# A vision tower on eight cores: the expert bias of six chunks chosen by VectorE and GpSimd instead of by a TensorE product

## The chip, the cores and the metric

One program runs on 8 cores of a Trainium2 chip, each core on two of the 16 images; the cores exchange nothing. The metric is the device time of one execution in microseconds, that of the slowest core. A profile shows the span, from the first to the last instruction of a core, which is shorter than this time. The engines are TensorE (PE, with its weight loads as PEld), VectorE (DVE), ScalarE (ACT), GpSimd (POOL) and SyncE (SP), which issues most of the transfers.

## The reference

A patch embedding, a differential attention, a low-rank feed-forward layer, a causal attention and a mixture-of-experts layer follow each other, each behind a layer norm and added to its input. The change is in the last layer:

```python
logits = x @ W_router                      # x: tokens x 256, 4 experts
expert_idx = jnp.argmax(logits, axis=-1)
h = jnp.einsum('th,ehi->tei', x, W1) + b1  # b1: 4 x 1024
h = jax.nn.gelu(h, approximate=False)
onehot = jax.nn.one_hot(expert_idx, E, dtype=x.dtype)
intermediate = jnp.einsum('te,tei->ti', onehot, h)
y = intermediate @ Wo + bo + x             # then a layer norm
```

So each token needs, for each of the 1024 inner features, the bias b1 of the one expert that the router chose for it.

## The kernel before, in words

A core holds T = 76 tokens (two images of 38) as columns: features lie on the 128 partitions. The 1024 inner features are FC = 8 chunks of 128. The program is written by hand: each engine has its own list of instructions, in the order given, and semaphores (`ev[...]`) hold an engine until another has finished. An engine never passes over an instruction that waits.

In the expert layer the one-hot rows `oh` are spread over all partitions by a product into PSUM bank 0 (line 563), and VectorE multiplies the normalised tokens by them for each of the four experts, into `xm` (line 976). The product `up(f)` (line 612) then adds all four experts for chunk f: eight matrix products (four experts, two halves of 256 features), of which all but the chosen expert's are with zeros. Chunk 0 goes another way (`up_all`, line 553, then `picked`, lines 993 to 995).

The bias: the four experts' b1 rows lie in `b1_part` as three bf16 parts (BP = 3), 96 rows in all. `ohT` (line 981) holds for each of the eight chunks the one-hot columns times a mask of the chunk's rows. For the first six chunks (FB = 6) one product of 456 columns into bank 3 (line 626, behind chunk 1) gives b1 of each token's expert, and ScalarE copies it to `b1_tok` (line 750). VectorE adds `b1_tok[f]` to chunk f's product into `up_b1` (`add_b1`, line 988; chunk 0 at line 998), and ScalarE applies Gelu (line 758). For chunks 6 and 7 a product of 76 columns adds the bias in PSUM (line 617), and Gelu reads PSUM.

TensorE's order in this stretch is up(1), the bias product, up(2), up(3), ... up(7). Between them lie the products `down(f, c)` (line 579), which need Gelu's result of chunk f and wait for it in TensorE's own list. Where they stand is written out by hand: `down(1, 0)` stands behind the second of the eight products of up(3), `down(0, 0)` behind the sixth, `down(2, 0)` behind the fourth of up(4). ScalarE works through the chunks in the order 1, 0, 2, 3, ... 7 (`FF_ORDER`). up(f) for f above 3 reuses a PSUM bank and waits for the Gelu of chunk f - 3. Two transposes of `h3b` (line 588) stand in up(5).

GpSimd's last instruction before the change is the power for `rstd3` (line 1108). The constant table `const` is one transfer on SP's queue, behind the three of the patches and ahead of all the weights (lines 265 to 282).

Of the kernel before, what the change touches and what calls it, by code (L numbers as in the profile page):

```python
# [17 lines left out]
BF16 = mybir.dt.bfloat16  # L18
ALU = mybir.AluOpType
ACT = mybir.ActivationFunctionType  # L20
# [3 lines left out]
P = 128  # L24
# [6 lines left out]
T = GB * S  # L31
# [17 lines left out]
NX, FF = 4, 1024  # L49
FC = FF // P  # L50
BP = 3
FB = 6
BR = BP * NX * FC
# [13 lines left out]

CONSTS = {"ident": P, "lam": 4 * D0, "lnwb": 2, "hmask": HR, "vmask": KT * D1,
          "vones": KT, "causal": S, "rowsel": P, "blk": H0 // EC, "bo": EC, "beta": EC,
          "tie": NX, "fmask": FC}  # L70

def tower_kernel(nc, embed, rows_sel, const, wqkv, w0, wl1, wr, b1, w1, wo2, gamma, out):
    with ExitStack() as ctx:
        def sb(name, shape, dt=F32):
            return ctx.enter_context(nc.sbuf_tensor(name, shape, dt))
# [5 lines left out]
        bank = [psum[:, i, :] for i in range(8)]  # L82
# [7 lines left out]
        part, at = {}, 0  # L90
        for name, width in CONSTS.items():
            part[name] = const_sb[:, at:at + width]
            at += width
        ident, blk, tie, fmask = part["ident"], part["blk"], part["tie"], part["fmask"][0:BR]
        lam_sb = part["lam"].rearrange("p (a b d) -> p a b d", a=2, b=2)
        hmask, vmask, vones = part["hmask"], part["vmask"][0:KR], part["vones"][0:KR]
        wqkv_sb = sb("wqkv_sb", [P, 3, EC, E])
# [99 lines left out]
        lcand = sb("lcand", [P, NX])  # L197
        oh = sb("oh", [P, NX], BF16)
        oh_rows = sb("oh_rows", [P, BR], BF16)
        ohT = sb("ohT", [BR, FC, T], BF16)  # L200
        b1_part = sb("b1_part", [BR, P], BF16)
        b1_rest = sb("b1_rest", [BR, P])
        b1_tok = sb("b1_tok", [P, FB, T])
        up_b1 = sb("up_b1", [P, FB, T])
        ohb = sb("ohb", [P, NX, T])
        picked = sb("picked", [P, NX, T])
        xbo = sb("xbo", [P, EC, T])
        h3b = sb("h3b", [P, EC, T])
# [24 lines left out]
            hc2_ready xn1_ready sq2_clear sq2_ready var2_done rstd2_ready r2b_done rmask_ready vscale_done vscale_ready  # L233
            q1_done k1_done q1_copied hc2_repeated km_ready v1_done v1_copied vb0_ready vb1_ready vb_ones keysel_ready s1_done s1_sub p1_ready pt_done pt_act pt_dve
            pv_done on_ready ot_done ot_copied wo1_done hc3_ready sq3_ready var3_done var3_ready rstd3_ready
            r3b_done b1_ready logit_done oh_ready oh_rows_ready ohb_done ohb_ready unpicked_done b1_done up_b1_ready b1_tok_ready ohT_done ohT_ready xn3_ready xm_ready up_done ff_ready
            mean_done xbo_ready y_done h3b_ready h3_turned h3_rows_ready y_ready key0_done query0_done key1_done query1_done eps_set std1_ready std2_ready std4_ready mean4_ready""".split()
        ev = {n: sem(n) for n in names}

# [47 lines left out]
        def _(pe):  # L288
            mm = nc.tensor.matmul

            def wait(name, n=1):
                pe.wait_ge(ev[name], n)
# [44 lines left out]
            for c in range(PC):  # L337
                if c in TOK_LOADS:
                    pe.wait_ge(d_embed[TOK_LOADS.index(c)], 16)
                for j in range(EC):  # L340
                    last = mm(h0[j], patches_sb[:, c, :], tok_w_sb[:, c, j * P:(j + 1) * P], start=(c == 0), stop=(c == PC - 1))  # L341
# [33 lines left out]
            for k, d in enumerate(dims):  # L375
                if d == POOL_DIMS:
                    wait("prod0_dve")
                elif d < POOL_DIMS and d % DIMS_A_STEP == 0:
                    wait("prod0_pool", d // DIMS_A_STEP + 1)
                last = mm(s0[:, 0], ident[0:T, 0:T], prod0[0:T, d].rearrange("p n m -> p (n m)"), start=(k == 0),  # L380
                          stop=(k == D0 - 1))
# [9 lines left out]
            for j in range(EC):  # L391
                for c in range(EC):
                    last = mm(bank[3][:, j:j + 1], wo0[:, c, j * P:(j + 1) * P], lnwb_s[:, 1:2],
                              start=(c == 0), stop=(c == EC - 1))
# [10 lines left out]
            for k, (m, name, n) in enumerate(terms):  # L405
                wait(name, n)
                for c in range(EC):
                    last = mm(bank[4 + c][:, 0:T], prodv[0:T, m, c * P:(c + 1) * P], ident[0:T, 0:T],  # L408
                              start=(k == 0), stop=(k == len(terms) - 1), is_transpose=True)
            last.then_inc(ev["at_done"], 1)  # L410
            n = H0 // EC
# [4 lines left out]
            last = mm(bank[6][0:T, 0:H0], ident[0:T, 0:T], eps_n[0:T, :], start=False, stop=True, skip_group_check=True)  # L416
# [25 lines left out]
            for c in range(EC):  # L442
                for r in range(RG):
                    mm(bank[4 * c + r][:, 0:HR * S], rowsel_b[:, :],
                       causal_b[:, :].unsqueeze(1).to_broadcast([S, HR, S]), start=True, stop=False,
                       skip_group_check=True)
# [41 lines left out]
            for b in range(GB):  # L488
                last = mm(value_scale[:, b:b + 1],
                          keysel[0:TH, b, :, :].rearrange("p j k -> p (j k)"),  # L490
                          rstd2[0:TH, :], start=True, stop=True)
# [6 lines left out]
            for g in range(KC):  # L498
# [6 lines left out]
                n = KR if g < KC - 1 else S  # L505
                i = (g >= PT0) + (g >= PT1)
                at = (g - (0, PT0, PT1)[i]) * P
                last = nc.tensor.transpose(turned[i][0:n, at:at + P], flat[:, g * KR:g * KR + n], ident[:, :])
# [5 lines left out]
            for g in range(KC):  # L514
# [4 lines left out]
                n = KR if g < KC - 1 else S  # L519
                for b in range(GB):  # L520
                    rows_ = slice(b * HALF, (b + 1) * HALF)
                    last = mm(mixed[g // MG][rows_, g % MG * VW:(g % MG + 1) * VW], pT[0:n, g, rows_], vb[0:n, b, g, :],
                              start=True, stop=True)
# [15 lines left out]
            for c in range(EC):  # L539
                wait("hc3_ready", c + 1)  # L540
                last = mm(bank[3][0:T, 0:NX], hc3T[:, c, :], wr_sb[:, c, :], start=(c == 0), stop=(c == EC - 1))
# [3 lines left out]
                last = mm(bank[6][0:T, 16:17], sq3[:, c, :], mean_col[:, :], start=(c == 0), stop=(c == EC - 1))  # L545
# [16 lines left out]
            for e in range(NX):  # L562
                last = mm(bank[0][:, e * T:(e + 1) * T], oh[0:T, e:e + 1].to_broadcast([T, P]), ident_b[0:T, 0:T],
                          start=True, stop=True)
# [36 lines left out]
            def up(f):  # L601
                o = up_bank[f % len(up_bank)]
                if f > len(up_bank):
                    wait("ff_ready", FF_ORDER.index(f - len(up_bank)) + 1)
                if f % 2 == 0:
                    pe.wait_ge(d_w1[f // 2], 16)
                for k in range(NX * EC):
                    e, c = k // EC, k % EC
                    if f == 1 and c == 0:
                        wait("xm_ready", e + 1)  # L610
                    n = T if (f, k) in down_behind or (f, k) in turned_behind or k == NX * EC - 1 else TP
                    last = mm(o[:, 0:n], w1_sb[:, f, c * NX + e, :], xm[:, e, c, 0:n], start=(k == 0),  # L612
                              stop=(k == NX * EC - 1), skip_group_check=True)
                    if k == NX * EC - 1:
                        last.then_inc(ev["up_done"], 1)
                    if k == 0 and f >= FB:
                        mm(o[:, 0:T], b1_part[:, :], ohT[:, f, :], start=False, stop=False, skip_group_check=True)
                    if (f, k) in down_behind:
                        down(*down_behind[f, k])
                    if (f, k) in turned_behind:  # L620
                        h3_turned(turned_behind[f, k])
                if f == 1:

                    wait("ohT_ready")
                    wait("b1_ready")
                    mm(bank[3][:, 0:FB * T], b1_part[:, :], ohT[:, 0:FB, :].rearrange("p f n -> p (f n)"), start=True,
                       stop=True).then_inc(ev["b1_done"], 1)

            for f in range(1, FC):
                up(f)  # L630
# [7 lines left out]
        def _(act):  # L638
            fn = nc.scalar.activation
            count = [0]  # L640

            def wait(name, n=1):
                act.wait_ge(ev[name], n)
# [47 lines left out]
            a = psum[:, 4:4 + EC, 0:T]  # L691
# [3 lines left out]
            n = H0 // EC  # L695
# [13 lines left out]
            for c in range(EC):  # L709
                wait("hc2_ready", c + 1)  # L710
                last = fn(sq2[:, c, :].rearrange("p (b k) -> p b k", b=GB)[:, :, 0:S],
                          hc2T[:, c, 0:T].rearrange("p (b k) -> p b k", b=GB), ACT.Square)
            last.then_inc(ev["sq2_ready"], 1)
            for c in range(EC):
                last = fn(hc2T_rep[:, c, :, :, :], hc2T[:, c, 0:T].rearrange("p (b k) -> p b k", b=GB).unsqueeze(2)
                          .to_broadcast([P, GB, KT, S]), ACT.Copy)
# [14 lines left out]
            for c in range(EC):  # L731
                wait("s1_sub", c + 1)
                x = prob[:, c * H1 // EC:(c + 1) * H1 // EC, :]
# [12 lines left out]
            fn(junk[:, 0:1], expo[:, 0:1], ACT.Gelu)  # L746
            wait("xm_ready", NX)
            fn(ohb[:, :, :], bank[0][:, 0:NX * T].rearrange("p (e n) -> p e n", e=NX), ACT.Copy).then_inc(ev["ohb_ready"], 1)
            wait("b1_done")
            fn(b1_tok[:, :, :], bank[3][:, 0:FB * T].rearrange("p (f n) -> p f n", f=FB), ACT.Copy).then_inc(ev["b1_tok_ready"], 1)  # L750
            for f in FF_ORDER:
                if f < FB:
                    wait("up_b1_ready", FF_ORDER.index(f) + 1)
                    x = up_b1[:, f, :]
                else:
                    wait("up_done", f)
                    x = up_bank[f % len(up_bank)][:, 0:T]
# [9 lines left out]
        def _(dve):  # L767
            tt, ts, red = nc.vector.tensor_tensor, nc.vector.tensor_scalar, nc.vector.tensor_reduce
            stt = nc.vector.scalar_tensor_tensor
            count = [0]  # L770

            def wait(name, n=1):
                dve.wait_ge(ev[name], n)
# [6 lines left out]
            def need(n):  # L780
                dve.wait_ge(s_dve, n)
# [75 lines left out]
            for m0, m1 in ((0, 2), (2, 4), (4, NV)):  # L857
                n = m1 - m0
# [116 lines left out]
            for e in range(NX):  # L975
# [2 lines left out]

            wait("ohT_done")  # L980
            tt(ohT[:, :, :], bank[3][0:BR, 0:T].unsqueeze(1).to_broadcast([BR, FC, T]),
               fmask.unsqueeze(2).to_broadcast([BR, FC, T]), ALU.mult).then_inc(ev["ohT_ready"], 1)

            def add_b1(f):

                wait("b1_tok_ready")
                wait("up_done", f)
                tt(up_b1[:, f, :], up_bank[f % len(up_bank)][:, 0:T], b1_tok[:, f, :], ALU.add).then_inc(ev["up_b1_ready"], 1)  # L988

            wait("unpicked_done")
            wait("ohb_ready")
            step(tt(picked[:, :, :], bank[5][:, 0:NX * T].rearrange("p (e n) -> p e n", e=NX), ohb[:, :, :], ALU.mult))
            step(red(up_b1[:, 0, :], picked[:, :, :].rearrange("p e n -> p n e"), AX, ALU.add))
            scaled = mark(tt(up_b1[:, 0, :], up_b1[:, 0, :], bank[6][:, 32:32 + T], ALU.mult))
            add_b1(1)
            need(scaled)
            tt(up_b1[:, 0, :], up_b1[:, 0, :], b1_tok[:, 0, :], ALU.add).then_inc(ev["up_b1_ready"], 1)
            add_b1(2)
            add_b1(3)  # L1000
# [107 lines left out]
            power(rstd3[0:T, :], var3[0:T, :], expo[0:T, 0:1]).then_inc(ev["rstd3_ready"], 1)  # L1108

# [84 lines left out]
```

## Time and profile before

| | us |
|---|---|
| median of 3 runs (lowest to highest) | 63.2 (62.56 to 65.66) |
| the profiled execution, its time | 63.14 |
| its span, core 0, the slowest | 61.3 |
| spans of the eight cores | 59.9 to 61.3 |
| TensorE busy in the span of core 0 | 53.5 (87%) |
| VectorE, ScalarE, GpSimd busy | 27.3, 22.7, 12.7 |

### The profile page before, as it was taken

How to read it: one execution, taken by the hardware profiler on the slowest of the kernel's cores; microseconds unless marked ns; L12 is line 12 of the kernel's file. 1: busy time of each engine (PE TensorE's matmuls, PEld its weight loads, DVE VectorE, ACT ScalarE, POOL GpSimd, SP SyncE). 2: the span in 40 equal slices, each digit the busy share in tenths (PEclk: the TensorE clock that was granted, in tenths of full speed). 3: DMA queues.
4: the chain of work that ended last, by engine and by line, in shares of the span. 5: the costliest groups of instructions: out<-in, count | busy, mean ns of one | idle time of the engine just before them, and what ended most of it. 6: DMA issues, size and time to landing. Idle time of an engine off the chain costs nothing.

```text
span 61.3 us, 1251 instructions; the slowest of 8 cores (59.9 to 61.3 us)
## 1 busy us (share of the span) xinstructions
PE 53.5 (87%) x480; PEld 47.2 (77%) x480; DVE 27.3 (45%) x97; ACT 22.7 (37%) x64; POOL 12.7 (21%) x37
## 2 busy tenths in 40 slices
PE   4999359898999799999999999999999999999400
PEld 3786339588896677879868869999999999999300
DVE  1000004949969624156979753689511511000650
ACT  2600000457479453337919233902610110132900
POOL 6920007639408960000004000300000000000000
PEclk9999999999999999999999999999999999999999
DMA  0799999998999999899951000000000000000001
GB/s 0 219 236 220 257 296 320 312 315 298 245 326 305 396 353 337 300 342 332 348 215 49 0 0 0 0 0 11 0 0 0 0 0 0 0 11 0 0 0 54
DMA packets 2550, 9.34 MB, mean 152 GB/s; under 512 B 452, under 2 KB 880, under 8 KB 1776
## 3 DMA queue, kind: packets, MB, share of 16 engines
q1 hardware_dynamic: 2480, 9.19, 48.1%
q8 instruction: 4, 0.07, 0.4%
q10 hardware_dynamic: 64, 0.06, 0.3%
q14 instruction: 2, 0.02, 0.1%
HBM read 9.17 MB, written 0.08 MB: 151 GB/s over the span
## 4 chain that ended last, share of the span: by engine, by line
PE 64%; DVE 14%; DMA 12%; ACT 2%; issue 2%; SPq 1%; DVEq 0%; ACTq 0%
PE psum L612 20%; DMA embed_sb<-in_embed 12%; PE psum L310 8%; PE psum L579 5%; PE psum L301 4%; PE psum L553 3%; PE psum L466 3%; PE psum L319 3%; PE psum L408 2%; DVE prod L838 2%; DVE psum L840 2%; PE psum L326 2%; PE psum L341 2%; PE psum L363 2%; SPq L267 1%
## 5 line engine op out<-in xcount | busy, mean ns | idle before, releaser
L612 PE MATMUL psum<-wide,w_sb 128*128 128x128 f32 (+1 forms) x112 | 14.6, 270 | 0.0
L612 PEld LDWEIGHTS psum<-wide,w_sb 128*128 128x128 f32 x112 | 14.0, 192 | 0.0
L301 PE MATMUL psum<-still 128*128 128x256 bf16 x50 | 8.2, 311 | 0.9 <-POOL still L1045 0.9
L301 PEld LDWEIGHTS psum<-still 128*128 128x128 bf16 x50 | 5.5, 115 | 2.0 <-POOL still L1045 0.9
L579 PE MATMUL psum<-wo_sb,wide 128*76 128x128 f32 x32 | 5.9, 274 | 0.0
L341 PE MATMUL psum<-embed_sb 128*76 128x128 f32 x24 | 3.2, 278 | 1.9 <-DMA embed_sb<-in_embed 1.9
L804 DVE BATCH_NORM_STATS2 stats<-psum 76x6 f32<-76x128 f32 x2 | 0.5, 295 | 8.8 <-PE psum L341 8.8
L341 PEld LDWEIGHTS psum<-embed_sb 128*76 128x76 f32 x24 | 2.6, 147 | 2.3 <-DMA embed_sb<-in_embed 2.3
L758 ACT ACTIVATE wide<-up_b 128x76 f32<-128x76 f32 x6 | 1.5, 264 | 7.0 <-DVE up_b L988 7.0
L988 DVE TENSOR_TENSOR up_b<-psum,b_tok 128x76 f32<-128x76 f32 x5 | 1.2, 238 | 6.4 <-PE psum L612 6.1
L669 ACT ACTIVATE hc0T<-psum 128x76 f32<-128x76 f32 x2 | 0.4, 233 | 9.0 <-PE psum L354 9.0
L310 PE MATMUL psum<-wide,wl_sb 128*128 128x128 f32 x24 | 3.6, 284 | 0.0
L579 PEld LDWEIGHTS psum<-wo_sb,wide 128*76 128x76 f32 x32 | 3.5, 148 | 0.0
L363 PE MATMUL psum<-wqkv_sb,hc0T 128*76 128x128 f32 (+1 forms) x20 | 3.0, 296 | 0.2 <-ACT hc0T L669 0.2
L310 PEld LDWEIGHTS psum<-wide,wl_sb 128*128 128x128 f32 x24 | 3.1, 191 | 0.1
L1012 DVE BATCH_NORM_STATS2 stats<-psum 76x6 f32<-76x128 f32 x2 | 0.5, 295 | 5.2 <-PE psum L579 5.2
L1104 POOL TENSOR_TENSOR vb<-v,const_sb 114x240 f32<-114x240 f32 x1 | 0.6, 617 | 10.2 <-ACT v L730 10.2
L310 PE MATMUL psum<-wide,w_sb 128*128 128x128 f32 x16 | 2.6, 295 | 0.0
L363 PEld LDWEIGHTS psum<-wqkv_sb,hc0T 128*76 128x76 f32 x20 | 2.2, 147 | 0.5 <-issue 0.3
L380 PEld LDWEIGHTS psum<-prod,const_sb 76*76 76x76 f32 x32 | 2.3, 148 | 0.4 <-DVE prod L832 0.4
L380 PE MATMUL psum<-prod,const_sb 76*76 76x64 f32 x32 | 2.4, 234 | 0.2 <-DVE prod L832 0.2
L1043 POOL TENSOR_TENSOR rstd<-var,expo 76x2 f32<-76x2 f32 (+1 forms) x2 | 1.3, 662 | 5.8 <-DVE var L962 5.3
(198 smaller groups left out, 101.5 us busy)
## 6 DMA issues: line engine op xcount, KB each, us to landing
w_sb<-in_w SPq DMA_DIRECT2D x4, 1024.0 KB, 18.6
wl_sb<-in_wl SPq DMA_DIRECT2D x1, 1024.0 KB, 10.6
wo_sb<-in_wo SPq DMA_DIRECT2D x1, 1024.0 KB, 14.7
embed_sb<-in_embed SPq DMA_DIRECT2D x3, 332.0 KB, 6.0
wqkv_sb<-in_wqkv SPq DMA_DIRECT2D x3, 256.0 KB, 6.1
w_sb<-in_w SPq DMA_DIRECT2D x1, 640.0 KB, 8.3
const_sb<-in_const SPq DMA_DIRECT2D x1, 217.5 KB, 5.7
out<-y SPq DMA_DIRECT2D x1, 80.0 KB, 1.7
```

Source lines behind the costliest of these rows:

```text
L301: mm(o, still[:, :].to_broadcast([P, P]), still[:, :].to_broadcast([P, WARM]), start=not started, stop=not started, skip_group_check=True)
L310: last = mm(dst[j], w[:, c, j * P:(j + 1) * P], x[:, c, :], start=(c == 0), stop=(c == EC - 1))
L319: last = mm(bank[7][:, 0:TP], neg_row_means[:, c:c + 1].to_broadcast([P, P]), x(c), start=False, stop=(stop and c == EC - 1))
L341: last = mm(h0[j], patches_sb[:, c, :], tok_w_sb[:, c, j * P:(j + 1) * P], start=(c == 0), stop=(c == PC - 1))
L363: last = mm(o, hc0T[:, c, :], wqkv_sb[:, i, c, cols], start=(c == 0), stop=(c == EC - 1))
L380: last = mm(s0[:, 0], ident[0:T, 0:T], prod0[0:T, d].rearrange("p n m -> p (n m)"), start=(k == 0), stop=(k == D0 - 1))
L466: last = mm(value_rows[b], keys, wv1[:, c, :], start=(c == 0), stop=(c == EC - 1))
L553: last = mm(unpicked[:, e, :], w1_sb[:, 0, c * NX + e, :], hc3T[:, c, :], start=(c == 0), stop=(c == EC - 1))
L579: last = mm(y_out[c], hT[:, f, 0:T], wo2_sb[:, f, c * P:(c + 1) * P], start=(f == 1), stop=(f == FC - 1), skip_group_check=True)
L612: last = mm(o[:, 0:n], w1_sb[:, f, c * NX + e, :], xm[:, e, c, 0:n], start=(k == 0), stop=(k == NX * EC - 1), skip_group_check=True)
L758: fn(hT[:, f, 0:T], x, ACT.Gelu).then_inc(ev["ff_ready"], 1)
L1043: return tt(dst, x, exponents, ALU.pow)
```

## The change

For chunks 0 to 5 the bias is no longer a product. The constant table gets b1 turned, `b1t`, with 4 values for each of the 8 chunks on every partition. Out of it and of `ohb` (the one-hot rows on all partitions, which ScalarE copies from PSUM at line 748) the token's bias is the sum over experts of `ohb[e] * b1t[f, e]`, in fp32. VectorE works it out for chunk 1, ahead of `picked`, in four dependent instructions; GpSimd for chunk 0, then for 2 and 3, then for 4 and 5, with three dependent instructions each. The product of line 626 and the copy of line 750 go; `ohT` keeps the last two chunks, and TensorE's waits for it move from chunk 1 to chunk 6.

```diff
-        ohT = sb("ohT", [BR, FC, T], BF16)
+        ohT = sb("ohT", [BR, FC - FB, T], BF16)
+        picked_b1 = sb("picked_b1", [P, NX, 2, T])
...
+                    if k == 0 and f == FB:
+                        wait("ohT_ready")
+                        wait("b1_ready")
                     if k == 0 and f >= FB:
-                        mm(o[:, 0:T], b1_part[:, :], ohT[:, f, :], start=False, stop=False, skip_group_check=True)
+                        mm(o[:, 0:T], b1_part[:, :], ohT[:, f - FB, :], start=False, stop=False, skip_group_check=True)
...
-                if f == 1:
-                    wait("ohT_ready")
-                    wait("b1_ready")
-                    mm(bank[3][:, 0:FB * T], b1_part[:, :], ohT[:, 0:FB, :].rearrange("p f n -> p (f n)"), start=True,
-                       stop=True).then_inc(ev["b1_done"], 1)
...
-            wait("b1_done")
-            fn(b1_tok[:, :, :], bank[3][:, 0:FB * T].rearrange("p (f n) -> p f n", f=FB), ACT.Copy).then_inc(ev["b1_tok_ready"], 1)
...
-            tt(ohT[:, :, :], bank[3][0:BR, 0:T].unsqueeze(1).to_broadcast([BR, FC, T]),
-               fmask.unsqueeze(2).to_broadcast([BR, FC, T]), ALU.mult).then_inc(ev["ohT_ready"], 1)
+            tt(ohT[:, :, :], bank[3][0:BR, 0:T].unsqueeze(1).to_broadcast([BR, FC - FB, T]),
+               fmask[:, FB:FC].unsqueeze(2).to_broadcast([BR, FC - FB, T]), ALU.mult).then_inc(ev["ohT_ready"], 1)
             def add_b1(f):
-                wait("b1_tok_ready")
+                wait("b1_one_ready" if f == 1 else "b1_tok_ready", {0: 1, 1: 1, 2: 2, 3: 2, 4: 3, 5: 3}[f])
                 wait("up_done", f)
...
+            wait("ohb_ready")
+            step(ts(b1_tok[:, 1, :], ohb[:, 0, :], b1t[:, 1, 0:1], None, ALU.mult))
+            for e in range(1, NX):
+                last = stt(out=b1_tok[:, 1, :], in0=ohb[:, e, :], scalar=b1t[:, 1, e:e + 1], in1=b1_tok[:, 1, :], op0=ALU.mult,
+                           op1=ALU.add)
+                if e < NX - 1:
+                    step(last)
+            last.then_inc(ev["b1_one_ready"], 1)
             wait("unpicked_done")
-            wait("ohb_ready")
...
             add_b1(1)
             need(scaled)
+            wait("b1_tok_ready", 1)
...
+            wait("ohb_ready")
+            for f0, f1 in ((0, 1), (2, 4), (4, 6)):
+                n = f1 - f0
+                x = picked_b1[:, :, 0:n, :]
+                step(tt(x, ohb[:, :, :].unsqueeze(2).to_broadcast([P, NX, n, T]),
+                        b1t[:, f0:f1, :].rearrange("p f e -> p e f").unsqueeze(3).to_broadcast([P, NX, n, T]), ALU.mult))
+                step(tt(x[:, 0:2], x[:, 0:2], x[:, 2:4], ALU.add))
+                tt(b1_tok[:, f0:f1, :], x[:, 0], x[:, 1], ALU.add).then_inc(ev["b1_tok_ready"], 1)
+                wait("b1_tok_ready", {1: 1, 4: 2, 6: 3}[f1])
...
+        "b1t": a(L1_ffn_b1).reshape(NX, FC, P).transpose(2, 1, 0),
```

`step` gives an instruction a semaphore of its own engine and waits for it, so the next one starts when this one has finished. The last block of added lines is GpSimd's.

## Rows read from the trace of the kernel before

**Rows 1.** The chain in order of time: start us, us, what; core 0.
```profile
11.73 0.14 issue
...
36.11 0.33 PE psum L530
...
42.93 0.20 PE psum L626
...
45.32 0.22 PE psum L579 x2
...
56.94 0.23 PE psum L579 x2
```

**Rows 2.** Timeline, 41 to 46 us, core 0: start us, us, engine, line, instruction.
```profile
41.32 0.78 DVE L981 TENSOR_TENSOR ohT<-psum,const_sb 96x608 bf16<-96x608 f32 x1
41.44 0.42 ACT L748 ACTIVATE ohb<-psum 128x304 f32<-128x304 f32 x1 [1.65 <-DVE wide L976]
42.02 0.46 DVE L993 TENSOR_TENSOR picked<-psum,ohb 128x304 f32<-128x304 f32 x1
42.52 0.67 DVE L994 TENSOR_REDUCE up_b<-picked 128x76 f32<-128x304 f32 x1
...
43.21 0.23 DVE L995 TENSOR_TENSOR up_b<-up_b,psum 128x76 f32<-128x76 f32 x1
...
44.98 0.24 DVE L988 TENSOR_TENSOR up_b<-psum,b_tok 128x76 f32<-128x76 f32 x1 [0.85 <-PE psum L612]
...
45.25 0.27 ACT L758 ACTIVATE wide<-up_b 128x76 f32<-128x76 f32 x1 [0.81 <-DVE up_b L988]
```

**Rows 3.** Groups by line and shape: busy us, mean ns of one | idle before.
```profile
L902 DVE TENSOR_SCALAR wl_sb<-wl_sb,nm_o 128x256 f32<-128x256 f32 x2 | 0.6, 350 | 0.0
L809 DVE TENSOR_SCALAR hc<-psum,mean 76x128 f32<-76x128 f32 x2 | 0.6, 343 | 0.0
L877 DVE SCALAR_TENSOR_TENSOR wide<-aT_sb,lnwb_s,psum 128x76 f32<-128x76 f32 x2 | 0.5, 288 | 0.8 <-PE psum L421 0.8
L817 DVE TENSOR_TENSOR lam_p<-const_sb 128x32 f32<-128x32 f32 x1 | 0.2, 175 | 0.0
...
L1080 POOL TENSOR_TENSOR w_sb<-w_sb 128x512 f32<-128x512 f32 x1 | 1.3, 1272 | 0.0
```

**Rows 4.** Timelines of GpSimd and of VectorE about 20 us, core 0.
```profile
18.61 1.80 POOL L1085 TENSOR_TENSOR prodv<-amix,v 76x256 f32<-76x256 f32 x3 [2.63 <-DVE amix L852]
20.36 0.29 POOL L1092 CAST b_part<-b_sb 96x128 bf16<-96x128 f32 x1
20.73 0.42 POOL L1094 TENSOR_TENSOR b_rest<-b_sb,b_part 96x128 f32<-96x128 f32 x1
...
20.11 0.33 DVE L863 TENSOR_TENSOR sums_both<-sums 76x8 f32<-76x8 f32 x1
```

**Rows 5.** Timeline about 13.3 us, core 0: both released by ScalarE's line 675.
```profile
13.32 0.73 POOL L1075 TENSOR_TENSOR prod<-qk 76x320 f32<-76x320 f32 x1 [1.08 <-ACT qk L675]
13.35 0.55 DVE L832 TENSOR_TENSOR prod<-psum,qk 76x384 f32<-76x384 f32 x1 [0.87 <-ACT qk L675]
```

**Rows 6.** Timeline, 48 to 50 us, core 0: weight loads of down(2, 0) and h3b.
```profile
48.03 0.22 PEld L579 LDWEIGHTS psum<-wo_sb,wide 128*76 128x76 f32 x2
...
49.68 0.16 PEld L588 LDWEIGHTS psum<-const_sb,h3b 128*76 128x76 f32 x1
```

**Rows 7.** Line 863, shortest (core 5) and longest (core 4): ns min/median/max.
```profile
L863 DVE TENSOR_TENSOR sums_both<-sums x1: 331/331/331, 19.7 to 19.7; 76x8 f32<-76x8 f32 x1
...
L863 DVE TENSOR_TENSOR sums_both<-sums x1: 336/336/336, 18.7 to 18.7; 76x8 f32<-76x8 f32 x1
```

**Rows 8.** Timeline about 10.4 us, core 2.
```profile
10.41 0.50 POOL L1064 COPY keysel<-const_sb 128x114 f32<-128x114 f32 x2
10.46 0.27 DVE L817 TENSOR_TENSOR lam_p<-const_sb 128x32 f32<-128x32 f32 x1
```

**Rows 9.** DMA issues: out<-in, engine, KB each, us to landing.
```profile
const_sb<-in_const SPq DMA_DIRECT2D x1, 217.5 KB, 5.7
```

More of the change, by code:

```diff
@@ L69 @@
           "vones": KT, "causal": S, "rowsel": P, "blk": H0 // EC, "bo": EC, "beta": EC,
-          "tie": NX, "fmask": FC}
+          "tie": NX, "fmask": FC, "b1t": FC * NX}
 def tower_kernel(nc, embed, rows_sel, const, wqkv, w0, wl1, wr, b1, w1, wo2, gamma, out):
@@ L94, in tower_kernel @@
         ident, blk, tie, fmask = part["ident"], part["blk"], part["tie"], part["fmask"][0:BR]
+        b1t = part["b1t"].rearrange("p (f e) -> p f e", f=FC)
         lam_sb = part["lam"].rearrange("p (a b d) -> p a b d", a=2, b=2)
@@ L235, in tower_kernel @@
             pv_done on_ready ot_done ot_copied wo1_done hc3_ready sq3_ready var3_done var3_ready rstd3_ready
-            r3b_done b1_ready logit_done oh_ready oh_rows_ready ohb_done ohb_ready unpicked_done b1_done up_b1_ready b1_tok_ready ohT_done ohT_ready xn3_ready xm_ready up_done ff_ready
-            mean_done xbo_ready y_done h3b_ready h3_turned h3_rows_ready y_ready key0_done query0_done key1_done query1_done eps_set std1_ready std2_ready std4_ready mean4_ready""".split()
+            r3b_done b1_ready logit_done oh_ready oh_rows_ready ohb_done ohb_ready unpicked_done up_b1_ready b1_tok_ready ohT_done ohT_ready xn3_ready xm_ready up_done ff_ready
+            mean_done xbo_ready y_done h3b_ready h3_turned h3_rows_ready y_ready key0_done query0_done key1_done query1_done eps_set std1_ready std2_ready std4_ready mean4_ready b1_one_ready""".split()
         ev = {n: sem(n) for n in names}
```

## The prediction

> **What bounds the kernel now.** I read the chain of waits in order of time first. From the product at 36.11 us to the last one, which starts at 56.94 us, every piece of it is a TensorE product [rows 1]; after that come the last normalisation and the store. So in the stretch that the change touches only two things can move the end: TensorE gets less to do, or it has to wait. The bias product of line 626 is one of these pieces: 0.20 us at 42.93 us [rows 1]. Then I read the timeline of VectorE and ScalarE behind the one-hot rows: what must be done before TensorE meets its next wait, that of down(1, 0), whose product is the piece at 45.32 us [rows 1, 2]. It needs the Gelu of chunk 1, so up_b1[1], so b1_tok[1].
>
> **Removed.** The product of line 626 is on the path: -0.20 us [rows 1]. ScalarE's copy of line 750 is off it: ScalarE has nothing else to do then. The ohT product shrinks from 96x608 (0.78 us [rows 2]) to 96x152 and so costs less than the 0.46 us of picked with its 304 columns [rows 2]. VectorE starts it at 41.32 us and is free by 41.78 us, before ohb, which ScalarE finishes at 41.44 + 0.42 = 41.86 us [rows 2]. That gain ends in the wait for ohb. The two waits moved to chunk 6 stand where both semaphores are long up: nothing.
>
> **Added on VectorE.** Before picked there are now one tensor_scalar and three scalar_tensor_tensor of 128x76, each behind the one before it. The nearest rows: 288 ns for the latter at 128x76 [rows 3]. For the former, with its scalar in a column, 343 ns for 128 columns out of PSUM and 350 ns for 256 from SBUF to SBUF [rows 3]: twice the columns in the same time. Between 76 columns (288 ns) and 128 (343 ns), both out of PSUM, a column costs (343 - 288) / 52 = 1.06 ns and nothing but the start 0.21 us. The second form, which is the one added, then costs half of it a column (0.21 + 256 x 0.00053 = 0.35 us), and 0.25 us for 76. With a gap of 0.035 us between dependent instructions (picked ends at 42.48 us, its sum starts at 42.52 us [rows 2]; three such gaps), undisturbed: 0.25 + 3 x 0.29 + 3 x 0.035 = 1.23 us, from 41.9 to E = 43.13 us, E being the end of b1_tok[1].
>
> **From E to TensorE.** Picked starts 0.08 us before its forerunner ends (42.02 us against 41.32 + 0.78 = 42.10 us), and the stretch from its start to the end of line 995 is 43.44 - 42.02 = 1.42 us [rows 2]. Add_b1(1) overlaps likewise and takes 0.24 us: E + 1.50 us. Gelu starts 0.03 us behind and takes 0.27 us [rows 2]: E + 1.80 us. From ScalarE's end to TensorE's product the trace shows 0.14 us [rows 1]: E + 1.94 us. Without line 626 TensorE would start down(1, 0) at 45.12 us. So E up to 43.18 us costs nothing, and each microsecond later costs one. Undisturbed, E = 43.13 us just fits: -0.20 us in all. The wait stands in TensorE's own queue: all later up and down products are behind it.
>
> **Added on GpSimd.** Nothing is queued behind this work, which starts on the same semaphore. Products and sums cost, by three 76x256 in 1.80 us and one 76x320 in 0.73 us, 0.70 us for 304 columns and 1.31 us for 608 [rows 4, 5]; by 96x128 in 0.42 us and 128x512 in 1272 ns, 0.81 and 1.48 us [rows 3, 4]. The forms (one input spread, one not) lie between, so I take 0.75 and 1.40 us for products, and from the second line 0.81, 0.48 and 0.31 us for the sums over 304, 152 and 76 columns; 0.08 us between dependent ones (20.36 + 0.29 to 20.73 us [rows 4]). Chunk 0: product 41.9 to 42.65 us, sums to 43.21 and 43.60 us. Chunks 2 and 3: product 43.68 to 45.08 us, sums to 45.97 and 46.53 us. Chunks 4 and 5: done at 49.46 us. TensorE loads for down(2, 0) at 48.03 us [rows 6]; add, Gelu and hand-over before it take about 0.72 us, so with the shift below b1_tok[2] may come at 47.63 us. It is hidden by 1.1 us.
>
> **What the two do to each other.** Here the trace speaks against the change. The tensor_tensor of line 863 has 8 columns and both inputs in SBUF. It started at 20.11 us inside GpSimd's third prodv product, took 0.33 us and ended at 20.44 us; GpSimd ended at 18.61 + 1.80 = 20.41 us [rows 4]. So it is on all eight cores, at 331 to 336 ns [rows 7]. Line 817, 32 columns, takes 175 ns on core 0 [rows 3] with its start ahead of GpSimd's; on core 2 it starts inside a copy of GpSimd's, takes 0.27 us and ends at 10.73 us; that copy is the first of two that take 0.50 us from 10.41 us [rows 8]. I read: an instruction of VectorE with two SBUF inputs waits out the GpSimd instruction that runs, ends 0.03 us behind it plus its own columns (0.1 us for 76), and gets its turn between two of GpSimd's. The three scalar_tensor_tensor have two SBUF inputs, ohb and b1_tok. Each meets one of GpSimd's instructions: the first ends at 42.75, the second at 43.31, the third at E = 43.70 us. That is 0.52 us past 43.18 us: a TensorE stall of 0.52 us at down(1, 0), net +0.32 us. Bounds: nothing waits, -0.20 us; GpSimd's first product starts behind the tensor_scalar instead of with it, E = 43.9 us, +0.5 us; GpSimd's prices by the lower or the upper line move E by 0.1 us.
>
> Further on, up_b1[0] and the xbo and h3b sums have two SBUF inputs too and lie beside GpSimd's later work. With one turn lost each, xbo and h3b wait to 48.2 and 49.1 us and h3b's last step ends at 49.4 us; its turn on TensorE loads at 49.68 us [rows 6], with the shift at 50.0 us. It fits; a turn more would add some 0.1 to 0.3 us.
>
> **The constant table** grows by 128 x 32 x 4 bytes = 16 KB over 217.5 KB, 7% of a transfer that lands in 5.7 us [rows 9]. The transfers behind it on SP's queue shift by at most 7% of that, 0.4 us if a busy queue were all it waits for; below, nothing. On the chain of waits no transfer of this queue ends last from its landing on, so I take nothing.
>
> **The sum** against the profiled execution's 63.14 us (span 61.3 us; the median of the runs shown is 63.2 us): 63.14 - 0.20 + 0.52 = 63.46, so 63.5 us.
>
> **The rivals.** (B) *The tensor_scalar waits as well.* If it too is held by GpSimd's first product, to 42.75 us, each later step slips by one GpSimd instruction, and the third scalar_tensor_tensor meets the 608-column product: E = 45.08 + 0.1 = 45.18 us, a stall of 2.0 us, net +1.8 us, 64.9 us: slower. It decides when GpSimd takes the first turn. For: released by the same ScalarE instruction, GpSimd started 0.03 us ahead of VectorE [rows 5]. Against: the tensor_scalar has one tensor input, and no row shows such a form held.
> The Trainium skill, SBUF — State Buffer, section Who interferes with whom, says that tensor_scalar with source and result in SBUF can take a mode that uses the port pair shared with GpSimd, and that whoever issues first then holds it for the whole instruction. By that rule (B) holds whenever GpSimd is first, and the sum is 64.9 instead of 63.5 us; no run here shows that form beside a streaming GpSimd instruction.
> (C) *No one waits.* E = 43.13 us and TensorE keeps the product's 0.20 us: 62.9 us. Against it stand lines 863 and 817.
> (D) *GpSimd becomes the bound.* If its work takes 1.4 times my price, b1_tok[2] comes at 41.9 + 1.4 x 4.63 = 48.4 us, 0.75 us past 47.63 us: 64.2 us. It decides above 1.24 times; the two price lines differ by 1.15 at most.
>
> **How the numbers follow.** Forecast (A) 0.45, (B) 0.35, (C) 0.15, (D) 0.05. (A) alone spans 63.3 to 63.9 us. Two per cent, about what a measurement of this kernel can tell from no change, is 1.26 us. (A), (C) and nearly all of (D) lie within: 0.63; (B) and the rest above: 0.35; faster by 2% would need more than all the work removed from the path: 0.02. The range, 62.8 to 65.1 us, takes in (C), (A), (D) and (B) up to 2.0 us net; some 0.1 is left out.
>
> **What would show it.** The changed profile should have no product of line 626; scalar_tensor_tensor on up to 128x76 of which each lasts 0.4 to 0.6 us instead of 0.29 us and ends just behind a GpSimd instruction; an idle TensorE of about half a microsecond before down(1, 0), released by ScalarE. A tensor_scalar of 0.25 us shows (A), one of 0.8 us and a third step of over 1 us (B), all at 0.29 us (C), a wait at down(2, 0) (D). The prediction is wrong if TensorE waits elsewhere, or if GpSimd's products cost outside 0.7 to 0.81 us and 1.31 to 1.48 us.

## The result, and the profile after

The changed kernel took 67.56 us (median of 6 executions, 67.37 to 70.75) where the kernel before took 63.34 us beside it: ratio 1.0718, 95% interval 1.0563 to 1.0872. Run again later (e11), it took 65.88 us over 63.05 us, ratio 1.0456 [1.0396, 1.0517]. It is slower, and its time lies above the predicted range (62.8 to 65.1 us) both times. In some executions of most kernels, the one before among them, single cores end 2 us or more late, most of them at a lower mean clock (in the profiles the lower clock from about 20 us on) and a few at full clock; ratios leave most of these out, and e11 and e12 show what is left without them.

The page of the profiled execution (67.54 us), core 5: span, busy time, and TensorE and its granted clock in 40 slices of 1.65 us.

```profile
span 65.8 us, 1262 instructions; the slowest of 8 cores (62.0 to 65.8 us)
...
PE 56.2 (85%) x479; PEld 49.4 (75%) x479; DVE 29.6 (45%) x101; ACT 22.0 (33%) x63; POOL 19.4 (29%) x46
...
PE   4988998999199799999999999999918999999600
...
PEclk9999999999998555599999999999999999999998
```

The hole near the end (1, then 8) is new: TensorE waits. The four slices of half clock in the middle lie ahead of the change. The view of the cores of the same execution says that the core shown is not the typical one:

```profile
core 0: 62.6 us, clock 1.000
core 1: 62.0 us, clock 1.000
core 2: 64.1 us, clock 0.973
core 3: 62.7 us, clock 1.000
core 4: 62.7 us, clock 1.000
core 5: 65.8 us, clock 0.944
core 6: 62.6 us, clock 0.992
core 7: 62.5 us, clock 0.992
```

Six cores at or near full clock need 62.0 to 62.7 us where the slowest before needed 61.3 us; core 2 has one more loss, core 5 another. So there are three parts to tell apart.

**The hole.** Timeline of core 5 from the end of `ohb` on (start us, us, engine, line, instruction; in brackets the idle time before and its releaser). These rows answer to [rows 2].

```profile
43.67 4.18 PE L614 MATMUL psum<-wide,w_sb 128*128 128x128 f32 x36
...
44.13 0.42 ACT L747 ACTIVATE ohb<-psum 128x304 f32<-128x304 f32 x1 [1.65 <-DVE wide L973]
44.58 0.80 DVE L989 TENSOR_SCALAR b_tok<-ohb,const_sb 128x76 f32<-128x76 f32 x1 [0.27 <-ACT ohb L747]
44.63 0.70 POOL L1120 TENSOR_TENSOR picked_b<-ohb,const_sb 128x304 f32<-128x304 f32 x1 [2.44 <-ACT ohb L747]
45.40 0.50 POOL L1122 TENSOR_TENSOR picked_b<-picked_b 128x152 f32<-128x152 f32 x1
45.42 2.30 DVE L991 SCALAR_TENSOR_TENSOR b_tok<-ohb,const_sb,b_tok 128x76 f32<-128x76 f32 x3
45.99 0.35 POOL L1123 TENSOR_TENSOR b_tok<-picked_b 128x76 f32<-128x76 f32 x1
46.41 1.22 POOL L1120 TENSOR_TENSOR picked_b<-ohb,const_sb 128x608 f32<-128x608 f32 x1
47.64 0.46 DVE L997 TENSOR_TENSOR picked<-psum,ohb 128x304 f32<-128x304 f32 x1
...
48.61 0.50 POOL L1123 TENSOR_TENSOR b_tok<-picked_b 128x152 f32<-128x152 f32 x1
...
48.99 0.23 DVE L985 TENSOR_TENSOR up_b<-psum,b_tok 128x76 f32<-128x76 f32 x1
...
49.25 0.58 ACT L755 ACTIVATE wide<-up_b 128x76 f32<-128x76 f32 x3 [4.70 <-DVE up_b L985]
...
49.57 0.44 PE L581 MATMUL psum<-wo_sb,wide 128*76 128x128 f32 x2 [1.72 <-ACT wide L755]
```

The tensor_scalar takes 0.80 us and ends at 45.38 us, 0.05 us behind GpSimd's first product (44.63 + 0.70 = 45.33 us). The three scalar_tensor_tensor take 2.30 us together (0.59, 0.39 and 1.26 us, with the gaps between them) and end at 47.72 us, 0.09 us behind the end of GpSimd's 608-column product (46.41 + 1.22 = 47.63 us). So E lies 3.17 us behind `ohb`, and down(1, 0) finds TensorE idle for 1.72 us. From the end of `ohb` to the end of TensorE's last product, the stretch that the change touches, it was 15.52 us before on all eight cores, and is 17.31 us on each core whose clock stays up: +1.79 us.

**The clock behind the hole.** Core 2 has the same hole, at 44.5 to 46.2 us, and then this (stretches of 3 us on core 2 and, below, on core 0: PE and PEld busy, with the number of instructions, DVE, ACT, POOL; granted clock; DMA share and GB/s):

```profile
43.00:46.00 3.00, 1.51 (x14) 1.36 (x13) 2.90 (x8) 0.10 (x1) 2.70 (x4) 1.00 0.00 0
...
47.00:50.00 3.00, 3.00 (x17) 3.00 (x16) 0.43 (x3) 0.16 (x1) 1.42 (x3) 0.50 0.00 0
...
47.00:50.00 3.00, 3.00 (x31) 3.00 (x31) 1.00 (x4) 0.27 (x1) 1.61 (x3) 1.00 0.00 0
```

After TensorE has stood idle for 1.71 us and worked again for 0.7 us, core 2's clock is at the lower of its two levels, 1.2 instead of 2.4 GHz, and 17 products run where core 0 runs 31. Its stretch is 18.93 us instead of 17.31: +1.62 us more. It falls on some of the cores only, but the metric is the slowest core.

**The early low clock** of core 5 (from 20.8 us on) is the third part. e1, e2, e11 and e12 ask whether the larger constant table brings it.

### The profile page after: what moved, and what is told of

Same layout as the page of the kernel before. It is cut to its first block, busy times and chain, and to the rows that moved or that the text cites. A ratio compares the mean times of both kernels' runs of the same rounds, so it can differ in the third digit from the quotient of the medians.

```text
span 65.8 us, 1262 instructions; the slowest of 8 cores (62.0 to 65.8 us)
## 1 busy us (share of the span) xinstructions
PE 56.2 (85%) x479; PEld 49.4 (75%) x479; DVE 29.6 (45%) x101; ACT 22.0 (33%) x63; POOL 19.4 (29%) x46
## 4 chain that ended last, share of the span: by engine, by line
PE 53%; DMA 20%; DVE 13%; ACT 4%; issue 3%; SPq 2%; DVEq 0%; ACTq 0%
DMA w_sb<-in_w 13%; PE psum L614 12%; PE psum L312 9%; DMA embed_sb<-in_embed 7%; PE psum L581 5%; PE psum L303 4%; DVE b_tok L991 3%; PE psum L321 3%; PE psum L468 3%; PE psum L410 2%; SPq L273 2%; PE psum L328 2%; ACT junk L653 2%; PE psum L395 2%; DVE wide L973 2%
## 5 line engine op out<-in xcount | busy, mean ns | idle before, releaser
L614 PEld LDWEIGHTS psum<-wide,w_sb 128*128 128x128 f32 x112 | 13.8, 192 | 0.0
L303 PE MATMUL psum<-still 128*128 128x256 bf16 x50 | 9.3, 341 | 0.9 <-POOL still L1050 0.9
L303 PEld LDWEIGHTS psum<-still 128*128 128x128 bf16 x50 | 6.0, 125 | 2.4 <-POOL still L1050 0.9
L1120 POOL TENSOR_TENSOR picked_b<-ohb,const_sb 128x608 f32<-128x608 f32 (+1 forms) x3 | 3.2, 1056 | 2.6 <-ACT ohb L747 2.4
L312 PE MATMUL psum<-wide,w_sb 128*128 128x128 f32 x16 | 3.6, 387 | 0.0
L312 PEld LDWEIGHTS psum<-wide,w_sb 128*128 128x128 f32 x16 | 3.2, 290 | 0.3 <-DVE wide L880 0.2
L653 ACT ACTIVATE junk<-w_sb 128x256 f32<-128x256 f32 x4 | 1.7, 414 | 3.1 <-DMA w_sb<-in_w 3.0
```

Source lines behind the costliest of these rows:

```text
L303: mm(o, still[:, :].to_broadcast([P, P]), still[:, :].to_broadcast([P, WARM]), start=not started, stop=not started, skip_group_check=True)
L312: last = mm(dst[j], w[:, c, j * P:(j + 1) * P], x[:, c, :], start=(c == 0), stop=(c == EC - 1))
L653: last = fn(junk[:, :], w[:, c, :], ACT.Copy, scale=-1.0 / E, accum_out=neg_means[:, c:c + 1])
L1120: step(tt(x, ohb[:, :, :].unsqueeze(2).to_broadcast([P, NX, n, T]), b1t[:, f0:f1, :].rearrange("p f e -> p e f").unsqueeze(3).to_broadcast ...
```

## The experiments

Three questions. Is the tensor_scalar held by GpSimd, and what decides it? Is the fall of the clock a consequence of the hole, or of the new work? Does the larger constant table bring the early low clock? Lines are those of the changed kernel where nothing else is said; a stretch is always from the end of `ohb` to the end of TensorE's last product.

**e3: the tensor_scalar alone reads PSUM** (bank 0, from which `ohb` is copied).

```diff
-            step(ts(b1_tok[:, 1, :], ohb[:, 0, :], b1t[:, 1, 0:1], None, ALU.mult))
+            step(ts(b1_tok[:, 1, :], bank[0][:, 0:T], b1t[:, 1, 0:1], None, ALU.mult))
```

> The changed kernel; only the first of VectorE's four instructions, the tensor_scalar, reads the one-hot row from PSUM bank 0 instead of its copy in SBUF. Theory B (the tensor_scalar was held by GpSimd's first product, and each later step slipped by one GpSimd instruction): tensor_scalar 0.29 us instead of 0.80 us, the third scalar_tensor_tensor ends behind GpSimd's second sum, 1.9 us behind ohb instead of 3.2 us, TensorE's stall at down(1, 0) falls from 1.72 to about 0.5 us, the stretch from ohb to TensorE's last product from 17.31 to about 16.0 us (before: 15.52 us). Rival (the tensor_scalar was long for another reason and the order of turns is no matter): the chain keeps its 3.2 us less 0.5 us.

Timeline of core 1:

```profile
41.54 0.30 DVE L989 TENSOR_SCALAR b_tok<-psum,const_sb 128x76 f32<-128x76 f32 x1 [0.27 <-ACT ohb L747]
41.58 0.70 POOL L1120 TENSOR_TENSOR picked_b<-ohb,const_sb 128x304 f32<-128x304 f32 x1 [2.45 <-ACT ohb L747]
41.87 1.51 DVE L991 SCALAR_TENSOR_TENSOR b_tok<-ohb,const_sb,b_tok 128x76 f32<-128x76 f32 x3
...
45.24 0.44 PE L581 MATMUL psum<-wo_sb,wide 128*76 128x128 f32 x2 [0.44 <-ACT wide L755]
```

With its source in PSUM the tensor_scalar runs through beside GpSimd's product, 0.30 us. The chain then meets GpSimd as forecast (A) said, E 1.88 us behind `ohb` (1.84 in the prediction). The stretch is 16.02 us, +0.50, and in the profiled execution no clock falls behind the 0.44 us of idle time. 65.40 us median of 4 (63.52 to 66.07), three of them with a core at a mean clock of 0.947 to 0.972; no ratio came of that.

**e4 and e8: all four instructions read PSUM** (e8 is e4 over more executions).

```diff
-            step(ts(b1_tok[:, 1, :], ohb[:, 0, :], b1t[:, 1, 0:1], None, ALU.mult))
+            step(ts(b1_tok[:, 1, :], bank[0][:, 0:T], b1t[:, 1, 0:1], None, ALU.mult))
...
-                last = stt(out=b1_tok[:, 1, :], in0=ohb[:, e, :], scalar=b1t[:, 1, e:e + 1], in1=b1_tok[:, 1, :], op0=ALU.mult,
+                last = stt(out=b1_tok[:, 1, :], in0=bank[0][:, e * T:(e + 1) * T], scalar=b1t[:, 1, e:e + 1], in1=b1_tok[:, 1, :], op0=ALU.mult,
```

> The changed kernel; all four instructions of VectorE's chain read the one-hot rows from PSUM bank 0, so none has two inputs in SBUF. Theory (only the two SBUF inputs bring the waiting): each of the three scalar_tensor_tensor 0.29 us, chain of 1.3 us behind ohb, no stall or up to 0.1 us at down(1, 0), stretch from ohb to TensorE's last product 15.3 to 15.5 us, time 63.0 to 63.4 us if nothing else is slower; still 65 to 66 us if theory T holds, since the table stays large. Rival (VectorE is slowed whatever it reads): chain 2 us or more, stall stays.

> The changed kernel with VectorE's chain out of PSUM once more, timed in more rounds: does it beat both kernels? The stretch from ohb to TensorE's last product was 15.46 us against 15.52 us before, so 0.06 us are left of the 0.20 us of the removed product. Both theories: the fast runs within 0.5% of the kernel before, 62.5 to 63.0 us.

Timeline of e8, core 1:

```profile
42.00 0.30 DVE L989 TENSOR_SCALAR b_tok<-psum,const_sb 128x76 f32<-128x76 f32 x1 [0.27 <-ACT ohb L747]
42.05 0.70 POOL L1120 TENSOR_TENSOR picked_b<-ohb,const_sb 128x304 f32<-128x304 f32 x1 [2.44 <-ACT ohb L747]
42.33 0.96 DVE L991 SCALAR_TENSOR_TENSOR b_tok<-psum,const_sb,b_tok 128x76 f32<-128x76 f32 x3
```

None of the four is held, the three scalar_tensor_tensor take 0.96 us instead of 2.30, the hole is gone, and the stretch is 15.46 to 15.48 us in both runs. e4: 65.87 us median of 4, lowest 62.95, no ratio. e8: 62.89 us of 12, ratio 0.9972 [0.9929, 1.0015]. So the same arithmetic costs nothing once VectorE has one input in PSUM. It wins nothing that can be measured either: of the product's 0.20 us only 0.05 come back. Two rows of the kernel before, core 0, beside the first row of the hole above, show where the rest stays:

```profile
42.97 2.35 PE L612 MATMUL psum<-wide,w_sb 128*128 128x128 f32 x20
45.15 0.39 PE L579 MATMUL psum<-wo_sb,wide 128*76 128x128 f32 x2
```

Counted from the end of `ohb`, the last product ahead of down(1, 0) ends at 45.32 - 41.86 = 3.46 us in the kernel before and at 47.85 - 44.55 = 3.30 us without line 626. So the removal gives some 0.15 us there, not 0.20. down(1, 0) started at 3.29 us and could now start at 3.14; it starts at 3.18 us, so Gelu of chunk 1 is still 0.04 us late. What the wait itself adds is told with the reasons below.

**e7: GpSimd starts behind VectorE's chain** instead of with it.

```diff
-            wait("ohb_ready")
+            wait("b1_one_ready")
```

> The changed kernel; GpSimd starts when VectorE's four instructions have finished instead of beside them. Theory (turns between the two): tensor_scalar 0.25 us and scalar_tensor_tensor 0.29 us each although they read the copy in SBUF, chain 1.26 us behind ohb, no stall at down(1, 0); GpSimd delivers b1_tok[2] 5.8 us behind ohb, a stall of some 0.3 us at down(2, 0): stretch 15.6 to 15.8 us, no fall of the clock, 63.4 to 63.6 us in the fast runs. Rival (VectorE's instructions are slow by their form, not by GpSimd): chain of 3 us, 17.3 us.

Timeline of core 1:

```profile
41.11 0.26 DVE L989 TENSOR_SCALAR b_tok<-ohb,const_sb 128x76 f32<-128x76 f32 x1 [0.27 <-ACT ohb L747]
41.40 0.96 DVE L991 SCALAR_TENSOR_TENSOR b_tok<-ohb,const_sb,b_tok 128x76 f32<-128x76 f32 x3
...
44.23 1.22 POOL L1120 TENSOR_TENSOR picked_b<-ohb,const_sb 128x608 f32<-128x608 f32 x1
...
44.26 1.28 DVE L1003 TENSOR_TENSOR up_b<-up_b,b_tok 128x76 f32<-128x76 f32 x1 [0.38 <-POOL b_tok L1123]
...
45.89 0.44 PE L581 MATMUL psum<-wo_sb,wide 128*76 128x128 f32 x2 [0.19 <-ACT wide L755]
```

The same instructions with the same SBUF operands take 0.26 and 0.96 us when GpSimd is silent. The hold moves on: L1003, up_b1[0] with two SBUF inputs, takes 1.28 us beside the 608-column product (0.23 in the changed kernel), and TensorE waits 0.19 us at down(0, 0), not at down(2, 0) as I had expected. Stretch 15.85 us; 63.09 us of 10, below the 63.4 to 63.6 us that I expected; ratio 1.0027 [0.9993, 1.0062].

**e9 and e10: who is first.** GpSimd fills one column (e9) or 256 (e10) ahead of its first product.

```diff
             wait("ohb_ready")
+            step(nc.gpsimd.memset(spare[:, 0:1], 0.0))
```

> The changed kernel; between the semaphore and its first product GpSimd fills one column of a spare tile with zeros, in sequence (0.10 us and a gap of some 0.06 us). In the changed kernel VectorE's tensor_scalar started 0.05 us ahead of GpSimd's product and was held for it all the same; here it is some 0.2 us ahead. If the first to start holds the other: tensor_scalar 0.25 us, product late by up to 0.1 us, stretch from ohb to TensorE's last product 16.0 to 16.3 us. If GpSimd wins whatever the order: tensor_scalar 0.8 us or more, stretch 17.3 us or more.

> The same with 256 columns (0.31 us): the tensor_scalar has finished when GpSimd's product starts. Theory of turns: tensor_scalar 0.25 us, then one GpSimd instruction for each of the three others, as with the tensor_scalar out of PSUM but 0.3 us later: stretch 16.2 to 16.4 us. Rival (GpSimd's product is no matter for the tensor_scalar): 0.8 us again.

Timeline of e9, core 1:

```profile
41.52 0.26 DVE L990 TENSOR_SCALAR b_tok<-ohb,const_sb 128x76 f32<-128x76 f32 x1 [0.27 <-ACT ohb L748]
41.82 1.71 DVE L992 SCALAR_TENSOR_TENSOR b_tok<-ohb,const_sb,b_tok 128x76 f32<-128x76 f32 x3
...
41.55 0.10 POOL L1118 MEMSET spare<- 128x1 f32 x1 [2.43 <-ACT ohb L748]
41.72 0.70 POOL L1122 TENSOR_TENSOR picked_b<-ohb,const_sb 128x304 f32<-128x304 f32 x1
```

and of e10, core 3:

```profile
41.58 0.39 DVE L990 TENSOR_SCALAR b_tok<-ohb,const_sb 128x76 f32<-128x76 f32 x1 [0.27 <-ACT ohb L748]
...
41.61 0.31 POOL L1118 MEMSET spare<- 128x256 f32 x1 [2.42 <-ACT ohb L748]
```

With 0.20 us of lead over the product the tensor_scalar is not held (0.26 us); with 0.05 us, in the changed kernel, it is (0.80 us). So the turn is not read from the recorded starts when they lie this close. One execution each: 63.46 and 63.74 us beside 62.91; stretches 16.18 and 16.40 us (15.52 + 0.66 and + 0.88), as expected. Not as expected is e10's tensor_scalar, 0.39 instead of 0.25 us: it ends 0.05 us behind the fill. A needless instruction of 0.10 us on GpSimd takes 1.13 us off the stretch.

**e5: the hole filled** with 15 small products into columns of PSUM that nothing reads; VectorE and GpSimd as in the changed kernel.

```diff
+                        if (f, k) == (3, 1):
+                            keep_warm(15)
```

> The changed kernel, with 15 products that write nothing used (128x256 bf16, 0.11 us each) on TensorE ahead of its wait at down(1, 0), so that it works through the stall of 1.72 us. Theory C (a core's granted clock falls because TensorE stood idle in the stall): the stretch from ohb to TensorE's last product stays at 17.3 us on every core, none shows a halved clock between 45 and 55 us, spans of undisturbed cores 61.9 to 62.9 us, time 64.7 us in the fast runs against 66.1 to 66.7 us with the stall open. Rival (the fall has another cause, such as GpSimd's and VectorE's work): one to five cores per execution still at a mean clock of 0.973 and 64 us.

The stretch behind the hole on core 1, by stretches as above:

```profile
43.50:46.00 2.50, 2.47 (x23) 2.02 (x22) 2.21 (x7) 0.48 (x3) 2.27 (x4) 1.00 0.00 0
...
46.80:50.20 3.40, 3.40 (x34) 3.40 (x34) 1.01 (x5) 0.27 (x1) 1.32 (x2) 1.00 0.00 0
```

TensorE does no more useful work in the hole than in the changed kernel, but is not idle; no core's clock falls in the profiled execution, and the stretch is 17.31 us on all eight. In the other three executions one core of 24 has a mean clock below 0.98 (0.967, where it fell is not known). 64.53 us of 4, ratio 1.0276 [1.0211, 1.0341]. That is the hole alone: 0.0276 x 62.97 = 1.74 us.

**e6: the hole without the change.** The kernel before, with three needless sums of 3.04 us in all on VectorE ahead of `picked`.

```diff
+            for n in (8, 8, 3):
+                step(red(spare[0:T, 0:n], prod1[0:T, 0:n], AX, ALU.add))
```

> The kernel before, with three needless sums of VectorE (some 2.7 us) ahead of picked; GpSimd does nothing there. Theory C (the stall alone brings the fall of the clock): a stall of about 1.5 us at down(1, 0), the stretch from ohb to TensorE's last product 17.1 us, and behind it a halved clock on one to five of the eight cores per execution, 66 us in the fast runs. Rival (the fall needs the new work): 63.3 + 1.6 = 64.9 us, clocks near 1 on all cores.

Timeline of core 1 and, from its page, the granted clock in 40 slices:

```profile
46.15 0.44 PE L580 MATMUL psum<-wo_sb,wide 128*76 128x128 f32 x2 [1.72 <-ACT wide L759]
```

```profile
PEclk9999999999999999999999999999965799999999
```

No GpSimd, no bias chain, the same idle time of 1.72 us, and the same fall: the stretch is 17.46 us, and 19.09 us on cores 1 and 2, whose clock fell. 66.30 us of 6, ratio 1.0563 [1.0473, 1.0653]. In each of the six executions 1 to 4 cores have a mean clock of 0.969 to 0.974. So the fall belongs to the hole, not to the new work.

**e1, e2, e11, e12: the constant table.** e1 is the kernel before with the 32 new columns, read by nothing; e2 the changed kernel with `b1t` in a transfer of its own at the end of SP's queue.

```diff
-          "tie": NX, "fmask": FC}
+          "tie": NX, "fmask": FC, "b1t": FC * NX}
```

> The kernel before, with the 32 columns of b1t added to the constant table and used by nothing. Theory T (the larger table delays the first transfers): ScalarE's wait for w0 grows from 0.4 to 1.6 us (mean 1.1 us over the cores before) to about 1.9 us, as in the changed kernel, and in some executions one core shows a granted clock of half for some us behind it, so that the time is 65 us or more. Rival (the lateness is not the table's): wait for w0 and time as before, 63.3 us.

> The changed kernel, with b1t out of the constant table and loaded by a transfer of its own at the end of SP's queue. If theory T holds: wait for w0 back to about 1.1 us, no core with a halved clock before 40 us, only the stall at down(1, 0) is left: 63.3 + 1.8 = 65.1 us, or 66.7 us where a core's clock falls behind the stall (+1.6 us on core 2 of the changed kernel). Rival: the early lateness stays, 67.5 us.

e1: 66.17 us of 4, the kernel before beside it 65.90 us of 9, and three of the four and six of the nine had a core 2 us or more late, some at a lower mean clock and some at full clock; no ratio, and inconclusive. e2: 66.43 us, ratio 1.0562 [1.0433, 1.0691]; stretch 17.31 us, 18.94 on the core whose clock fell behind the hole. That interval overlaps with that of the change, so it decided nothing on the early low clock. Hence both questions again, side by side and over more executions: e11 is the changed kernel itself, e12 is e1.

> The changed kernel itself once more, beside e12. Open is the third part of its ratio of 1.0718: 1.79 us from the stall and 1.62 us from the halved clock behind it make 3.41 us on the slowest core, 66.4 us over 63.0 us, a ratio of 1.054. Theory C (chance: the early low clock about 20 us, worth another 1 us in the first runs, falls on kernels alike): ratio 1.050 to 1.060. Theory T (the larger constant table brings it): ratio 1.065 to 1.075, with a core of a mean clock about 0.94 in most executions.

> The kernel before with the larger constant table, whose new columns nothing reads. Theory C: ratio 0.997 to 1.003, and cores with an early low clock as often as in the kernel before of the same call. Theory T: ratio 1.01 or more, or such cores in most executions and in few of the kernel before.

e12: 62.88 us of 12, ratio 1.0003 [0.9961, 1.0045]: the table costs nothing. e11: 1.0456, below both theories. The view of the cores of e11's profiled execution:

```profile
core 0: 63.5 us, clock 0.970
core 1: 63.7 us, clock 0.973
core 2: 61.9 us, clock 0.997
...
core 7: 62.6 us, clock 0.999
```

Five cores here fell behind the hole (stretch 18.94 us), three did not (17.31). In its six executions 5, 4, 3, 1, 3 and 2 of the 8 cores have a mean clock of 0.968 to 0.973, which is what this fall gives; in the 18 of the kernel before beside it, no core has, and in e12's 12 two cores of 96 have. And no core of e11's profiled execution has an early fall. So the difference between 1.0718 and 1.0456 goes with the early low clock, which was in both executions that entered the first ratio (one core at 0.944, one at 0.939), and which the table does not cause.

The traces say more of the early low clock. Core 5 of the changed kernel, ahead of its fall at 20.8 us:

```profile
17.90 1.02 PE L395 MATMUL psum<-lnwb_s,w_sb 128*128 128x1 f32 x8 [1.38 <-ACT w_sb L659]
```

TensorE waits there for ScalarE, which waits for weights (`w_sb`) to land. In the 14 profiled executions, 112 cores, this wait is 0.5 us or longer on 11 cores, and the five cores with an early fall are among them (0.51 to 1.38 us); the other six, up to 1.05 us, kept their clock. So the early fall, too, goes with an idle TensorE, though no experiment tested that. ScalarE's own wait for these weights, a mean of 1.9 us over the cores of the changed kernel's first profile, is 1.7 us in e2 with the small table, 1.3 in e11 and 1.1 us in e12 with the large one. What makes the weights late was not tested.

## Why the prediction was wrong

- **What bounds the kernel, and where the change can act**: right. All new time is the wait at down(1, 0) and what follows from it.
- **The step that failed**: "Undisturbed" for the tensor_scalar, at 0.25 us: the choice of (A) over (B). It took 0.80 us, as (B) had it. (B)'s steps then followed: the third scalar_tensor_tensor met the 608-column product, E came 3.17 us behind `ohb` (3.32 predicted, with GpSimd's product at 1.40 instead of 1.22 us), and the stretch grew by 1.79 us (1.8 predicted). The agreement of 1.79 with 1.8 is in part luck: the idle time was 1.72 us where (B) had a stall of 2.0, and 0.27 us that (B) did not count made up for it. The argument against (B), that no row shows an instruction with one tensor input held, was the absence of a row, not a row.
- **(B)'s condition**, "when GpSimd takes the first turn": by the recorded starts VectorE was first by 0.05 us, and was held, so the recorded order would have decided wrongly. e9 and e7 show the other side. The bound that I gave for GpSimd behind the tensor_scalar, E = 43.9 us, is 2.04 us behind `ohb`; e9 measured 41.82 + 1.71 - 41.49 = 2.04 us. The Trainium skill, SBUF — State Buffer, section Who interferes with whom, which says that tensor_scalar from SBUF to SBUF can need the port pair shared with GpSimd, gave the right case; the trace agrees with 0.80 us beside GpSimd, 0.26 us alone and 0.30 us from PSUM. That the first to issue holds the ports, which the prediction took from the same section, can't be read off these starts.
- **The term that was missing**: no rival had a fall of the clock. It costs 18.94 - 17.31 = 1.63 us on a core on which it falls, and moved the slowest core by some (0.0456 - 0.0276) x 63 = 1.1 us. (B) and this term make 63.14 + 1.8 + 1.1 = 66.0 us; that this is near e11's 65.88 is no test, as the 1.1 us is taken from e11. The first measurement, 67.56 us, holds the early low clock besides, which no rival had either.
- **What a stall costs**: I counted idle time only. In e3, e9, e10 and the changed kernel the stretch grows by -0.20 plus the idle time of the row (0.44, 0.59, 0.81, 1.72 us) plus 0.26 to 0.27 us. So (A)'s net +0.32 us would have been +0.50, as e3 measured. The traces take the 0.27 us apart. Without a wait, down(1, 0) is recorded as starting some 0.16 us before the product ahead of it ends (45.15 against 45.32 us), an overlap that a wait destroys and that the idle time does not count. Its second product starts 0.17 us behind the first instead of 0.11, as the weight load that otherwise lies under the product before starts only with the wait's end: 0.06 us. And the removed product was worth 0.15 us, not 0.20. In e6, where that product stays, the rest is 1.94 - 1.72 = 0.22 us.
- **From E to TensorE**: two errors that nearly cancel. The 45.32 us of [rows 1] is a piece of the chain and not the start of down(1, 0), which is 45.15 us; and the hand-over from ScalarE to TensorE took 0.05 us here, not 0.14. So E could be 3.14 - 1.85 = 1.29 us behind `ohb` without cost, where I had 1.32.
- **Two SBUF inputs wait for GpSimd**: right (e3 against e4; L1003 in e7). **GpSimd's prices**: 0.70 and 1.22 us for the products, 0.82, 0.50 and 0.35 us for the sums: the first is at my lower bound, the second below its bound of 1.31, which I had named as a sign of being wrong. b1_tok[2] came 4.56 us behind `ohb` (4.67 predicted), and (D) did not happen. **The table**: nothing, right (e12).

Neither e7 nor e8 beats the kernel before. Moving `add_b1(1)` ahead of `picked` would give Gelu of chunk 1 some 1.4 us by my estimate from the 1.42 us between picked and line 995 [rows 2], but down(1, 0) would then need another PSUM bank; this was not tried.

## What to carry to other kernels

Before moving work to VectorE and GpSimd at once, list which of VectorE's instructions take all their tensors from SBUF, single-input ones too, and price each at the GpSimd instruction beside it; one input in PSUM, or a start behind the chain, removes the hold. A stall of TensorE on the critical path is not priced by its idle time: add the overlap with the product before it and the weight load that no longer hides, and the clock that may fall afterwards. On eight cores a loss that falls on one of them is paid by all.

## What the runs showed of the hardware

- 1.72 us without a product, in a stretch that was dense before, is followed on 1 to 5 of 8 cores by 3.4 us at 1.2 GHz, 0.4 to 1.1 us after work resumes; 0.44 us (e3), 0.59 us (e9) and 0.81 us (e10) at the same place are followed by none in their profiled executions. These are no limits: near 17 us, waits of 0.51 to 1.38 us were followed by a fall on 5 of 11 cores. Which cores it hits changes from execution to execution.
- In e10 a 256-column fill on GpSimd, which reads nothing, held the tensor_scalar too: 0.39 us instead of 0.26, ending 0.05 us behind the fill, though it had started 0.03 us ahead of it.
- A VectorE instruction that is held shows as a long instruction, not as idle time: the page's busy share of VectorE rose from 44.5% (27.3 of 61.3 us) to 45% of a longer span, and only the mean of the form (0.26 us against 0.80) tells.
